# Gathered attention in a fused transformer block on one Trainium2 core: scores of two heads as a pair of row halves, value products with the values stationary, and the softmax division ahead of the transposes

## The edit

Two heads now make one step. Their score products alternate between the upper and the lower 64 rows of the array and fill two banks. The exponential also gives the row sum; VectorE divides the unnormalized weights in SBUF at the head of a later step (`divide`), ahead of the transposes, and "T" transposes four blocks of two heads. "O" has the values as stationary operand, two heads in two column halves, so its output is already transposed; "oT", "oa" and the ones column go. The null value's part goes through a small transpose "nT" and one float32 matmul with a weight computed once, ahead of the loop. O of heads 4 to 7 and T of heads 6 and 7 run in the next phase. The last normalization moves from VectorE to ScalarE. "q" waits for ScalarE's high part of the gathered rows alone, and "k" for VectorE's low part.

```diff
 HEAVY_TILES = (
-    ("ga 0 gather", "S 0 heads", "S 1 heads", "skv 0 gather", "ga 1 gather", "T 0 heads", "S 2 heads"),
-    ("T 1 heads", "S 3 heads", "O 0 heads", "oT 0 final"),
-    ("T 2 heads", "S 4 heads", "q 0 gather", "O 1 heads", "hv 0 final"),
-    ("T 3 heads", "S 5 heads", "k 0 gather", "O 2 heads"),
-    ("T 4 heads", "S 6 heads", "sc 0 final", "O 3 heads", "sc 1 final"),
-    ("T 5 heads", "S 7 heads", "k 1 gather", "O 4 heads"),
-    ("T 6 heads", "v 0 gather", "O 5 heads"),
-    ("T 7 heads", "O 6 heads", "v 1 gather", "O 7 heads"),
+    ("S 0 heads", "S 1 heads", "ga 0 gather", "O 2 final"),
+    ("T 3 final", "nT 0 final", "skv 0 gather", "ga 1 gather"),
+    ("S 2 heads", "S 3 heads", "O 3 final", "q 0 gather"),
+    ("T 0 heads", "k 0 gather", "hv 0 final"),
+    ("S 4 heads", "S 5 heads", "O 0 heads", "sc 0 final"),
+    ("T 1 heads", "sc 1 final", "k 1 gather"),
+    ("S 6 heads", "S 7 heads", "v 0 gather", "O 1 heads"),
+    ("T 2 heads", "v 1 gather"),
 )
...
# ScalarE
-                                        ins = nc.scalar.activation(ph[:, n % 4, :], b[:, 0:NKV + 1], ACT.Exp, bias=nmh[:, n:n + 1])
+                                        ins = nc.scalar.activation(ph[:, n % 4, :], b[:, 0:NKV + 1], ACT.Exp, bias=nmh[:, n:n + 1],
+                                                                   accum_out=sumh[:, n:n + 1])
...
+                                if "final" in has and m == 7:
+                                    act.wait_ge(h_nmr, before(f, "final") + 1)
...
+                                    for t in range(T):
+                                        nc.scalar.activation(outb[:, par, t, :], sums[:, t, :], ACT.Identity, bias=nmr[:, t:t + 1],
+                                                             scale=sc2[:, 1, t:t + 1]).then_inc(h_y, 1)
...
# VectorE
+                        def divide(j, f, of):
+
+                            g, pair, slots = f - (j == 3), slice(2 * j, 2 * j + 2), 2 * (j % 2)
+                            dve.wait_ge(*taken(g, "S", 2 * j + 1))
+                            link(nc.vector.reciprocal(rech[:, pair], sumh[:, pair]))
+                            for r in range(2):
+                                nc.vector.tensor_scalar(ph[:, slots + r, 0:NKV], ph[:, slots + r, 0:NKV],
+                                                        rech[:, 2 * j + r:2 * j + r + 1], None, ALU.mult).then_inc(h_div, 1)
+                            if had(g, "final"):
+                                dve.wait_ge(h_full, full(g - 1, "nT", 0))
+                            nc.vector.tensor_tensor(pn[:, of, pair], ph[:, slots:slots + 2, NKV:NKV + 1].rearrange("p h a -> p (h a)"),
+                                                    rech[:, pair], ALU.mult).then_inc(h_div, 1)
...
+                                if "heads" in has and m % 2 == 0:
+                                    for n in (m, m + 1):
+                                        dve.wait_ge(h_full, full(f, "S", n))
+                                        nc.vector.reduce_max(nmh[:, n:n + 1], bank(f, "S", n)[:, 0:NKV + 1], AX.X, negate=True).then_inc(h_max, 1)
+                                if m == 0 and "final" in has:
+                                    divide(3, f, 1 - par)
+                                if m in (2, 4, 6) and "heads" in has:
+                                    divide(m // 2 - 1, f, par)
...
                                     if kind == "O":
-
-                                        ins = nc.vector.scalar_tensor_tensor(out=ou[:, n, :], in0=nv_b[:, n, :],
-                                                                             scalar=ph[:, n % 4, NKV:NKV + 1], in1=b[:, 0:W2H],
-                                                                             op0=ALU.mult, op1=ALU.add)
+                                        dve.wait_ge(h_hi, high(f, kind, n))
+                                        ins = nc.vector.tensor_tensor(oaT[:, LO, n, :], b[:, 0:NQ], oaT[:, HI, n, :], ALU.subtract)
...
-                                if "final" in has and m == 4:
+                                if "final" in has and m == 5:
                                     dve.wait_ge(*taken(f, "sc", 1))
                                     for t in range(T):
                                         ins = nc.vector.bn_stats(st2[:, t, :], sums[:, t, :])
...
# TensorE
-                                        r = D2 * (n % 2)
-                                        ins = product(b[:, 0:NKV + 2], lambda part: qh[r:r + D2, par, part, n // 2, :],
-                                                      lambda part: kh[r:r + D2, par, part, n // 2, :], True, True)
+                                        into = (b, bank(f, kind, n + 1))
+                                        for step_, (of_q, of_k) in enumerate(((LO, HI), (HI, LO), (HI, HI))):
+                                            for r in range(2):
+                                                ins = nc.tensor.matmul(into[r][:, 0:NKV + 2], qh[D2 * r:D2 * r + D2, par, of_q, n // 2, :],
+                                                                       kh[D2 * r:D2 * r + D2, par, of_k, n // 2, :], start=step_ == 0, stop=step_ == 2)
+                                                if step_ == 2:
+                                                    ins.then_inc(h_full, 1)
+                                        continue
                                     elif kind == "T":
-                                        pe.wait_ge(*taken(f, "S", n))
-                                        for s in range(2):
-                                            ins = nc.tensor.transpose(b[:, s * P:(s + 1) * P], ph[:, n % 4, s * P:(s + 1) * P], ident[:, :])
+                                        pe.wait_ge(h_div, 3 * (4 * before(f, "final" if n == 3 else "heads") + n + 1))
+                                        for i in range(4):
+                                            h, s = 2 * (n % 2) + i // 2, i % 2
+                                            ins = nc.tensor.transpose(b[:, i * P:(i + 1) * P], ph[:, h, s * P:(s + 1) * P], ident[:, :])
...
                                         for s in range(2):
-                                            ins = nc.tensor.matmul(b[:, 0:W2H], pTh[:, n % 4, s * P:(s + 1) * P],
-                                                                   vh[:, par, s, n, :], start=s == 0, stop=s == 1)
+                                            for r in range(2):
+                                                h = 2 * n + r
+                                                ins = nc.tensor.matmul(b[D2 * r:D2 * r + D2, 0:NQ], vh[:, of, s, D2 * h:D2 * (h + 1)],
+                                                                       pTh[:, n % 2, (2 * r + s) * P:(2 * r + s + 1) * P],
+                                                                       start=s == 0, stop=s == 1, skip_group_check=True)
...
-                                        pe.wait_ge(*taken(f, "ga", 1))
+                                        pe.wait_ge(h_hi, high(f, "ga", 1))          # q
...
+                                        pe.wait_ge(*taken(f, "ga", 1))              # k
...
-                                        pe.wait_ge(*taken(f, "oT"))
+                                        pe.wait_ge(*taken(f, "O", 3))
+                                        pe.wait_ge(*taken(f, "nT"))
+                                        nc.tensor.matmul(b[:, 0:E], pnT[:, :], nw[:, :], start=True, stop=False)
```

More of the change, by code:

```diff
@@ L30 @@
 M2 = IN2 // P
-W2H = D2 + 1
 MASKED = -1.0e9
@@ L987, in block_kernel @@
             xq = sb3("xq", [P, C, NQ]); xkv = sb3("xkv", [P, 2, C, NKV], F32R); skv = sb3("skv", [P, 2])
-            qh = sb3("qh", [P, 2, 2, M2, NQ], F32R); kh = sb3("kh", [P, 2, 2, M2, NKV + 2], F32R); vh = sb3("vh", [P, 2, 2, H2, W2H])
-            nmh = sb3("nmh", [P, H2]); ph = sb3("ph", [P, 4, NKV + 1]); pTh = sb3("pTh", [P, 4, NKV])
-            ou = sb3("ou", [P, H2, W2H]); rech = sb3("rech", [P, H2]); oa = sb3("oa", [P, IN2]); oaT = sb3("oaT", [P, 2, M2, NQ], F32R)
+            qh = sb3("qh", [P, 2, 2, M2, NQ], F32R); kh = sb3("kh", [P, 2, 2, M2, NKV + 2], F32R); vh = sb3("vh", [P, 2, 2, IN2])
+            nmh = sb3("nmh", [P, H2]); ph = sb3("ph", [P, 4, NKV + 1]); pTh = sb3("pTh", [P, 2, 2 * NKV])
+            sumh = sb3("sumh", [P, H2]); rech = sb3("rech", [P, H2]); pn = sb3("pn", [P, 2, P]); pnT = sb3("pnT", [P, NQ]); oaT = sb3("oaT", [P, 2, M2, NQ], F32R)
             hv = sb3("hv", [P, 2, E], F32R); base = sb3("base", [P, T, E]); sums = sb3("sums", [P, T, E])
-            st2 = sb3("st2", [P, T, 6]); mv2 = sb3("mv2", [P, T, 2]); sc2 = sb3("sc2", [P, 2, T])
+            st2 = sb3("st2", [P, T, 6]); mv2 = sb3("mv2", [P, T, 2]); sc2 = sb3("sc2", [P, 2, T]); nmr = sb3("nmr", [P, T])
             outb = sb3("outb", [P, 2, T, E])
-            h_w, h_whi, h_zero, h_init = (c3.enter_context(nc.semaphore(n)) for n in ("h_w", "h_whi", "h_zero", "h_init"))
```

(67 more changed lines are left out.)

25 lines of the change are left out of this document (12 added, 13 removed).

## The program it belongs to

```python
def heavy_attn(xq, ctx, scores_kv, gamma, Wq, Wkv, Wout, null_kv):   # xq: 128 rows, ctx: 256 rows
    xq, ctx = _rms(xq, gamma), _rms(ctx, gamma)
    q = (xq @ Wq.T).reshape(b, -1, H, DH).transpose(0, 2, 1, 3)       # H = 8, DH = 64
    kv = (ctx @ Wkv.T).reshape(b, -1, H, 2 * DH).transpose(0, 2, 1, 3)
    k, v = kv[..., :DH], kv[..., DH:]
    v = v * scores_kv[:, None, :, None]
    k, v = (jnp.concatenate([n, t], axis=2) for n, t in ((nk, k), (nv, v)))   # the null key and value
    attn = jax.nn.softmax(jnp.einsum('bhid,bhjd->bhij', q, k) * SCALE, axis=-1)
    o = jnp.einsum('bhij,bhjd->bhid', attn, v).transpose(0, 2, 1, 3).reshape(b, -1, H * DH)
    return o @ Wout.T
```

## Baseline

| what | before |
|---|---|
| median time of 3 runs | 4893.03 us (4892.91 to 4896.12) |
| the profiled execution | 4882.3 us, span 4880.6 us |
| TensorE / VectorE / ScalarE / GpSimd busy, whole span | 89% / 64% / 52% / 26% |
| the same in 4200 to 4400 us, inside the loop | 190.4 / 138.9 / 83.3 / 81.4 of 200 us, granted clock 1.00 |
| one phase of the loop (eviction of the query product, start to start, 4200.44 and 4226.31 us) | 25.87 us |
| TensorE, start to start, per tile: S / T / O / oT | 0.56 / 0.32 / 0.39 / 0.45 us |
| the same: ga / skv / q / k / hv / sc / v | 1.57 / 0.91 / 1.89 / 1.53 / 1.51 / 0.58 / 1.4 us |
| VectorE, start to start, in 4200 to 4227 us: two row maxima / statistics of LayerNorm (bn_stats, bn_aggr and the wait between) / one reciprocal with its wait | 0.74 to 0.83 / 1.96 / 0.24 us |
| VectorE: eight head evictions, 128x65 each / output normalization, four 128x256 | 0.19 each / 1.67 us in all |

### Its profile

The page is one execution under the profiler, slowest core; times in us unless marked ns, Lnnn a source line. Parts: engine busy times, 40 slices in busy tenths (PEclk is TensorE's granted clock), DMA queues, the critical chain, the costliest instruction groups (busy, mean ns, idle before and its releaser), DMA issues. The chain is left out here.

```text
span 4880.6 us, 76833 instructions
## 1 busy us (share of the span) xinstructions
PE 4339.8 (89%) x27192; PEld 2672.7 (55%) x27192; DVE 3103.3 (64%) x6175; ACT 2532.9 (52%) x5407; POOL 1289.9 (26%) x1367
## 2 busy tenths in 40 slices
PE   3799999999999999999999999999998529999998
PEld 1355555555555555555555555555554318888887
DVE  3566666666666666666666666666663466766665
ACT  0355555555555555555555555555566524444443
POOL 1022222222222222222222222222222114344433
PEclk8899999999999999999999999999999759999998
DMA  3222222121222212122211222211110011222221
GB/s 108 75 64 70 72 62 66 62 62 62 69 67 66 65 62 62 62 65 74 62 62 62 68 70 68 66 62 62 59 39 14 15 38 64 65 73 76 73 65 61
DMA packets 192662, 307.38 MB, mean 63 GB/s; under 512 B 40416, under 2 KB 80288, under 8 KB 192288
## 3 DMA queue, kind: packets, MB, share of 16 engines
q1 hardware_dynamic: 192288, 302.48, 19.8%
HBM read 182.52 MB, written 117.70 MB: 62 GB/s over the span
## 5 line engine op out<-in xcount | busy, mean ns | idle before, releaser
L695 DVE TENSOR_REDUCE nmax<-PS 128x2 f32<-128x1024 f32 x1024 | 1252.3, 1223 | 705.8 <-PE PS L950 705.4
L584 ACT ACTIVATE probs<-PS 128x1024 f32<-128x1024 f32 x1024 | 1048.0, 1023 | 565.8 <-PE PS L937 562.3
L531 POOL TENSOR_TENSOR pl_own<-pl_own,recl 128x768 f32<-128x768 f32 x192 | 281.5, 1466 | 1183.2 <-DVE recl L757 1183.2
L937 PE MATMUL PS<-qs,ks 50*128 50x512 f32 x2048 | 517.5, 502 | 28.8 <-ACT probs L584 25.8
L804 PE MATMUL PS<-probs,vx 128*17 128x512 f32 x4096 | 540.8, 600 | 0.0
L950 PE MATMUL PS<-ks,qs 48*128 48x512 f32 x2048 | 441.7, 426 | 65.2 <-DVE nmax L695 47.0
L563 ACT ACTIVATE pl_own<-PS,nml 128x256 f32<-128x256 f32 (+1 forms) x768 | 337.1, 450 | 111.0 <-DVE nml L706 64.5
L937 PEld LDWEIGHTS PS<-qs,ks 50*128 50x128 f32 x2048 | 192.4, 185 | 362.8 <-issue 255.5
L912 PE MATMUL PS<-qk,vl 128*64 128x256 f32 (+3 forms) x2560 | 229.0, 325 | 95.7 <-ACT qk L624 95.4
L912 PEld LDWEIGHTS PS<-qk,vl 128*64 128x64 f32 x2560 | 190.5, 139 | 216.8 <-ACT qk L624 192.3
L205 PE MATMUL PS<-xlT,wl 128*128 128x512 f32 x512 | 224.7, 439 | 68.1 <-DVE xlT L763 68.1
(11 more groups left out here) (232 smaller groups left out, 8977.0 us busy)
## 6 DMA issues: line engine op xcount, KB each, us to landing
parts_d<-parts SPq DMA_DIRECT2D x256, 256.0 KB, 2.0
qs<-parts_d SPq DMA_DIRECT2D x768, 64.0 KB, 2.2
ks<-parts_d SPq DMA_DIRECT2D x768, 64.0 KB, 2.2
xT_s<-in_xT_dram SPq DMA_DIRECT2D x32, 512.0 KB, 3.7
xn<-in_x_dram SPq DMA_DIRECT2D x32, 512.0 KB, 3.8
norm_d<-xn SPq DMA_DIRECT2D x32, 512.0 KB, 2.6
light_d<-x SPq DMA_DIRECT2D x32, 512.0 KB, 3.2
norm<-norm_d SPq DMA_DIRECT2D x32, 512.0 KB, 4.9
```

Source lines behind the costliest of these rows:

```text
L531: nc.gpsimd.tensor_tensor(wide, wide, recl[:, h, 0:3].rearrange("p (j a) -> p j a", a=1) .broadcast_to([P, 3, 2 * P]), ALU.mult).then_inc( ...
L584: nc.scalar.activation(probs[:, 2 * (n % 3):2 * (n % 3) + 2, :], PS[:, 2:4, :], ACT.Exp).then_inc(s_p, 1)
L695: nc.vector.reduce_max(top[:, u // 2 % 4, u % 2, :], PS[:, 0:2, :], AX.X, negate=True).then_inc(s_max, 1)
L937: ins = nc.tensor.matmul(PS[:, 2 + a, :], ks[par][rows, slot, t * P:(t + 1) * P], qs[par][rows, slot, :], start=True, stop=True)
```

## Expected

TensorE sets the loop's pace at 25.87 us per phase; 3.5 us less work leaves 21.1 busy, and about 4 idle makes 25.5. The gain, 0.4 us x 31 phases = 12 us, gives 4880 us, range 4838 to 4920.

## Timing with the edit

New time over old: 1.0208, so slower.

| | before | after |
|---|---|---|
| median | 4892.91 us (5 runs, 4883.20 to 4896.12) | 4990.54 us (5 runs, 4983.27 to 5012.72) |
| ratio after / before | | 1.0208, 95% interval 1.0186 to 1.0230 |
| profiled execution, its span | 4882.3, 4880.6 us | 5012.72, 5010.9 us |
| one full phase of the loop, mean, by the starts of the query product's eviction | 25.89 us (20 phases, 4096.90 to 4614.63) | 29.73 us (17 phases, 4114.49 to 4619.83) |

The kernel became slower by 98 us, and the loop over the 32 sequences holds it: a phase is 3.8 us longer, some 119 us over 31 of them. That is read from the two profiled executions, which lie 130 us apart, more than the medians: the one after was the slowest of its five, 22 us above its median.

A forecast was written before the change was run, and what follows sets the result against it.

The forecast's parts named there:

- Work that leaves TensorE: Loop, per phase: score products, transposes, oT and value products shrink, nT and null matmul add 0.6; net 3.5 us less.
- its smaller terms: TensorE per phase: transposes 0.7 us off, oT 0.45 off, value products 0.7 off, nT and null matmul 0.6 added.
- Two pauses behind the division: Transposes of heads 2 and 3: 3.5 us chain against 1.75 of TensorE work; heads 4 and 5: 4.9 against 2.6.
- The first step that failed: Division on VectorE: two multiplies priced like the one-hot row of 0.35 us; no wait named for heads 0 and 1.
- The second step that failed: TensorE's pauses lower its clock: named only within the way to the other side, with no size of its own.
- The four microseconds of pauses: TensorE in the loop: waiting for VectorE's division makes about 4 us idle per phase.
- The forecast's own two terms: Loop phase on TensorE: about 21.1 us busy and about 4 us idle.
- a sum was rounded down: Phase forecast of 25.5 us, with the steps' sum rounded down as before's measured phase asks.
- The way named for the other side: VectorE's chains at two transposes cost 0.7 us more each and TensorE's clock falls: 4925 us; chance of slower 0.30.
- the two chains it named: VectorE's work ahead of the transposes of heads 2 and 3 and of heads 4 and 5, 0.7 us more each.

## Afterwards

### Why the forecast had two pauses right and the side wrong

The forecast was 4880 us in a range of 4838 to 4920, a small gain; it came out at 4990.5 us, 98 us slower than before.

**The main cause.** TensorE stands at the transposes, waiting for VectorE's division: 180.0 us in the loop, where it had waited 27.7 us for the exponential there. Before the change, transposes needed only the exponential; after it they also need a reciprocal, two multiplies and a small product, behind two row maxima, and TensorE goes through its list in order, so everything behind a late transpose is late as well. Per phase of the loop, TensorE has 2.9 us less work, idles 4.5 us more (5.7 against 1.2) and loses 2.2 us to a lower clock: 3.8 us more in all, 29.73 us against 25.89. When only the transposes of heads 2 to 5 were put behind the key, scatter and value products of their own steps, with no work taken out, the kernel took 4836.8 us instead of 4990.5. Started later, GpSimd's split of rows, which held one of the division's multiplies, gave 71 us by itself, and both edits together 4805.3 us, faster than the 4889 before the change. So the change is slower by the order in which its work meets, and not by the work.

**Work that leaves TensorE: nearly right.** The forecast took 3.5 us per phase off, to 21.1 us busy. Two scores in row halves take 0.55 us, the price of one before; a pair's value products 0.59 (0.6 estimated). With the waits mostly removed TensorE is busy 21.8 us per phase at full clock, against 24.7 before the change, 2.9 us less; the forecast was 0.6 to 0.7 us too generous here. Which of its smaller terms holds that isn't found.

**Two pauses behind the division: right.** From VectorE's list, 1.75 and 2.3 us of pause were summed ahead of the transposes of heads 2 and 3 and of heads 4 and 5. The trace shows 1.66 and 2.27.

**The first step that failed: a third pause, ahead of the transposes of heads 0 and 1.** The forecast gave them no wait and no reason for it: the multiplies were priced at 0.35 us each from a like instruction, wherever they stand. There one of them took 2.5 us, since it was held until GpSimd's subtraction of the row split (2.34 us) ended, and TensorE paused for 2.1 to 2.8 us in the 18 of 32 phases where it did, 1.7 us in the mean of all. The forecast looked at TensorE, VectorE and ScalarE, and not at what GpSimd does in the same microseconds. With GpSimd's split started after the second division, all else the same, the pause was gone and the kernel took 4919.7 us, 71 us less. That it is not a slow moment but a matter of the form of the instruction is shown by changing forms in place: a multiply that also writes its row sum took 0.47 to 0.48 us in all of 256 cases, 42 of them begun inside GpSimd's split, and the next instruction with two SBUF operands was held for up to 2.3 us in its stead; with that one replaced as well, the hold passed to a column copy. The Trainium skill, in "SBUF — State Buffer", section "Who interferes with whom", says that VectorE and GpSimd share one port pair, that `tensor_scalar` and copies can take it in their two-port modes but not in the form that writes out its accumulator, that two SBUF inputs contend with a GpSimd instruction that reads SBUF, and that the second one to start waits for the whole of the first. These traces agree on which forms are held and which pass, and on the wait for the whole, by ends that coincide to within 0.15 us; the ports themselves no trace shows, and the multiplies of 2.5 us began within 0.02 us of the subtraction, too close to say which was second.

**The second step that failed: the clock was a risk in a subordinate clause, and was in no term of the sum.** The four microseconds of pauses were added to matmuls at full speed. Behind pauses the granted clock fell to 0.50 and 0.66 in windows of 3 and 4 us, and twelve key products took 2.66 instead of 1.52 us. Inside the loop, busy time per phase is 24.0 us where the same work at full clock takes 21.8: 2.2 us per phase, a term as large as a pause. It came back by itself once the pauses were short: 0.94 with GpSimd's split moved, 1.00 with the transposes moved. The Trainium skill, in "TensorE: Matmul & The Clock Gate", section "What's actually happening", describes a throttled default of 1.2 GHz that activity releases to 2.4 GHz; the trace agrees with the two levels, granted clocks of 0.50 and 1.00: the key products' spacing went from 0.127 to 0.22 us, a factor of 1.75, behind a pause.

**The sum again.** 21.8 us of work (21.1 forecast), 5.7 us of pauses (4.0 forecast) and 2.2 us of slower clock (none forecast) make 29.7 us, and the trace has 29.73 us per full phase. The forecast's own two terms make 25.1 us; it wrote 25.5, and the 0.4 us between them have only the words that a sum was rounded down, which would not raise it. Against 25.87 us before the change this left a gain of 0.4 us, and each of the three errors alone (0.7, 1.7 and 2.2 us) was larger than that.

**The way named for the other side** (chains on VectorE longer by 0.7 us each, and a lower clock, 4925 us) had the clock, and the wrong chain: the two chains it named were on time. Their 2 x 0.7 us over 31 phases are 43 of its 45 us, so the clock stood in it with some 2 us for the whole kernel, where it took 2.2 us in each phase.

What isn't settled: with the transposes moved the time fell by 154 us, more than the 3.1 us per phase of pauses would give (96 us). In the traces the phase lost 3.5 us of idle time and, with the clock up from 0.91 to 1.00, 2.1 us of busy time. The multiplies met GpSimd less often with it (601 to 406 ns in the mean), and no run parts that from the order itself. Why the clock fell behind some pauses and stayed at 1.00 behind others, such as one of 2.74 us, is open too. That the normalization's move to ScalarE and the queries' earlier start cost or gave anything was not tried by itself; no idle time of TensorE names the first.

### What to carry to other kernels

When an operation is put between two stages of a pipeline, write down for each consumer the last thing that it waits for and what the in-order queue of its engine holds behind it; then put work that needs nothing from that chain ahead of the consumer. Moving two groups of transposes in the list was worth 154 us, where the 2.9 us of matmul work saved per phase had been eaten up by waits and a lower clock.

Where VectorE gets new SBUF-to-SBUF work, look at GpSimd's timeline in the same microseconds: a two-column instruction took 2.34 us there. What paid was to move GpSimd's instruction (71 us); changing the form of the one that was held passed the hold on to the next and gave nothing (15 us more) or next to nothing (5 us less). And sum pauses together with the clock that follows them, since with 5.7 us of pauses in a phase of 29.7 the clock took another 2.2.

### What the runs showed of the hardware that was not expected

A VectorE instruction of 128x2 elements with two SBUF operands, 0.15 us by itself, took 2.34 us beside a GpSimd `tensor_tensor` of 128x1024 elements (2.34 us), which itself was not slower than elsewhere (2.34 to 2.40 us). A 128x256 float32 multiply by a per-row scalar took 0.35 us, and 0.48 us plus a 0.08 us accumulator read in the form that also sums; only the second form passed beside GpSimd.

The plain multiply also held GpSimd where it came first. Kernel after the change, VectorE's and GpSimd's timelines:
```profile
4139.30 1.40 DVE L1296 TENSOR_SCALAR ph<-ph,rech 128x256 f32<-128x256 f32 x2
```
```profile
4139.37 1.18 POOL L1219 CAST nsplit<-norm 128x1024 fp32r<-128x1024 f32 x1 [1.83 <-DMA norm<-norm_d]
```
The cast began 0.07 us behind a multiply and took 1.18 us instead of 1.04; the four casts that began 0.07 to 0.13 us behind one took 1.12 to 1.18 us, and each ended 0.9 us behind its end. With the multiply in the summing form no cast took over 1.04 us.

Six score matmuls of 64 rows and 258 columns, alternating between the row halves, took 0.55 us from start to start, and three on one half took 0.56 before: the second head cost nothing.
